# A Mamba block on one core: five of 32 drives from VectorE to GpSimd, with their decays in PSUM, the last feed-forward matmul as a step of its own, and state copies and transfers on other engines

**Trace summary.** How to read it: one execution, slowest core, us unless ns; L and a number is a source line. 1 busy time by engine, 2 the same in 40 slices (tenths; PEclk the granted TensorE clock), 3 DMA queues, 4 the chain that set the end, 5 groups by cost and what they waited for, 6 DMA issues and landing times.

```text
span 18079.6 us, 195402 instructions
## 1 busy us (share of the span) xinstructions
PE 14730.2 (81%) x32306; PEld 5519.8 (31%) x32306; DVE 17290.4 (96%) x19618; ACT 12172.7 (67%) x16084; POOL 13384.5 (74%) x14289
## 2 busy tenths in 40 slices
PE   1777888888888888888888888888888888888888
PEld 0332333333333333333333333333333333333332
DVE  8888999999999999999999999999999999999999
ACT  0113777777777777777777777777777777777776
POOL 0002888888888888888888888888888888888887
PEclk9898888898889888888888889888888888899988
DMA  4324888888888888888888888888888888888887
GB/s 173 113 109 153 281 282 278 282 280 283 280 283 282 282 282 281 279 279 280 280 281 280 283 278 284 278 282 282 281 280 281 282 281 280 279 284 283 285 277 259
DMA packets 1353745, 4807.92 MB, mean 266 GB/s; under 512 B 157016, under 2 KB 157536, under 8 KB 1337312
## 3 DMA queue, kind: packets, MB, share of 16 engines
q1 hardware_dynamic: 1256416, 4572.24, 74.7%
q10 hardware_dynamic: 79872, 168.09, 2.9%
q0 software_dynamic: 17408, 67.11, 1.0%
HBM read 4571.69 MB, written 167.77 MB: 262 GB/s over the span
## 4 chain that ended last, share of the span: by engine, by line
DVE 26%; issue 24%; ACT 21%; PE 16%; POOL 10%; DVEq 1%; ACTq 1%; DMA 1%; POOLq 0%; SPq 0%
DVE arena L1093 14%; ACT arena L619 8%; PE PS L829 7%; POOL arena L383 7%; DVE arena L1022 4%; DVE PS L1084 3%; PE PS L817 2%; PE PS L800 2%; POOL rlu L389 2%; PE PS L826 2%; ACT wlog L559 2%; PE PS L809 1%; ACT vab L557 1%; ACT L589 1%; ACT arena L589 1%
## 5 line engine op out<-in xcount | busy, mean ns | idle before, releaser
L383 POOL TENSOR_TENSOR arena<-arena 128x512 f32<-128x512 f32 x8192 | 10509.8, 1289 | 1343.3 <-DVE arena L1093 920.3
L1093 DVE TENSOR_TENSOR_SCAN arena<-arena,init,PS 128x512 f32<-128x512 f32 x8192 | 10446.4, 1275 | 0.2
L829 PE MATMUL PS<-arena,ident 128*128 128x512 f32 x16384 | 8185.1, 633 | 581.5 <-POOL arena L383 581.4
L619 ACT ACTIVATE arena<-dt,aneg 128x512 f32<-128x512 f32 x8192 | 5489.8, 713 | 1242.0 <-DVE arena L1093 1146.2
L1084 DVE TENSOR_TENSOR PS<-arena,PS 128x512 f32<-128x512 f32 x8192 | 5580.8, 681 | 114.6 <-DVE PS L1060 105.4
L829 PEld LDWEIGHTS PS<-arena,ident 128*128 128x128 f32 x16384 | 3172.1, 202 | 5507.5 <-issue 3740.5
L800 PE MATMUL PS<-yn,wfc 64*128 64x512 f32 x2048 | 1328.8, 975 | 1543.4 <-ACT arena L589 865.9
L377 POOL TENSOR_TENSOR init<-arena,keepc 128x2 f32<-128x2 f32 x4096 | 915.3, 223 | 1132.9 <-DVE arena L1093 1128.9
L356 POOL DMA_DIRECT2D x_scratch<-arena x64 | 48.4, 756 | 1577.1 <-DVEq L1026 1542.9
L716 PE MATMUL PS<-arena,dgw 128*128 128x512 f32 x2048 | 936.9, 618 | 316.6 <-DVE dgw L1008 169.7
L826 PE MATMUL PS<-xc,dgd 128*128 128x512 f32 x1024 | 896.5, 972 | 364.8 <-DVE yz L1101 364.8
(11 more groups left out here) (152 smaller groups left out, 13246.3 us busy)
## 6 DMA issues: line engine op xcount, KB each, us to landing
arena<-bc_scratch SPq DMA_DIRECT2D x8192, 512.0 KB, 5.0
xn<-xn ACTq DMA_DIRECT2D x512, 128.5 KB, 4.0
arena<-in_x SPq DMA_DIRECT2D x64, 1024.0 KB, 4.7
x_scratch<-arena POOLq DMA_DIRECT2D x64, 1024.0 KB, 4.6
xl<-x_scratch ACTq DMA_DIRECT2D x128, 512.0 KB, 7.1
arena<-x_scratch SPq DMA_DIRECT2D x128, 512.0 KB, 5.6
out_y<-fin SPq DMA_DIRECT2D x128, 512.0 KB, 6.0
arena<-in_x SPq DMA_DIRECT2D x48, 1152.0 KB, 5.0
```

The lines of the kernel that those rows point to most:

```text
L383: pool.tensor_tensor(prod[:, r, :], hst[:, r, :], crep[:, q % RING, :], ALU.mult).then_inc(q_prod, 1)
L619: act.activation(decay[:, q % DEEP, :], dt[:, j, c * T:(c + 1) * T], ACT.Exp, scale=aneg[:, n:n + 1]).then_inc(q_exp, 1)
L829: pe.matmul(PS[:, Y_BANK, :], ident[:, :], prod[:, q % DEEP, :], start=False, stop=(n == NS - 1), skip_group_check=True).then_inc(q_sum, 1)
L1093: dve.tensor_tensor_scan(hst[:, q % DEEP, :], decay[:, q % DEEP, :], PS[:, drive_bank(q), :], init[:, q:q + 1], ALU.mult, ALU.add).then_in ...
```

**Timings so far.**

| what | value |
|---|---|
| time, median of 3 runs | 18109.97 us (18104.19 to 18120.62) |
| the profiled execution | 18081.22 us, span 18079.6 us |
| busy: VectorE / GpSimd | 17290.4 us (96%) / 13384.5 us (74%) |
| busy: ScalarE / TensorE | 12172.7 us (67%) / 14730.2 us (81%) |
| one scan / one product on GpSimd | 1275 ns / 1289 ns, x8192 each |
| one drive / one decay | 681 ns / 713 ns, x8192 each |
| one state copy on GpSimd (init, L377) | 223 ns, x4096 |
| DMA moved | 4807.92 MB, 266 GB/s in the mean |

**Task.**

```python
# x: (4, 256, 128, 128) float32. Layer 0 (a dynamic 3x3 convolution) comes first; layer 1 is:
def mamba(x, ...):                                   # x: (16, 16384, 64), DI = 128, NS = 16
    xc, z = split(x @ W_in.T)
    xc = silu(causal_conv(xc, W_conv, 4) + b_conv)
    x_dbl = xc @ W_xproj.T
    dt = softplus(x_dbl[..., :4] @ W_dt.T + b_dt)
    Bm, Cm = x_dbl[..., 4:20], x_dbl[..., 20:]
    a  = exp(dt[..., None] * A)                      # the decay
    bx = dt[..., None] * Bm[:, :, None, :] * xc[..., None]   # the drive
    h  = a_t * h + b_t                               # the scan over 16384 positions
    y  = einsum('bdn,bn->bd', h, c_t)                # product with C and sum over 16 states
    return ((y + xc * D_par) * silu(z)) @ W_outp.T

ym = layernorm(mamba(xs), g_norm1, b_norm1)
ym = gelu(ym @ W_fc1.T + b_fc1) @ W_fc2.T + b_fc2 + skip_scale * xs
y  = silu(batchnorm(einsum('bchw,oc->bohw', ym, W_out)))
x  = x + y
```

**Change tried.** GpSimd makes the drives of the states at places 5, 8, 26, 28 and 30 of each 32 (ten of 64 a tile), in a ring of three SBUF buffers, five slots ahead. For that it keeps its own dt times x in SBUF, and the Exp of those ten writes its decay to the PSUM bank that the drive had, one slot ahead of the scan. The final states of a tile, two by two, are copied to `init` by ScalarE, two slots behind the scan, no longer by GpSimd. The fourth matmul of the first feed-forward product, which waits for the first GELU, stands at slot 23 and not behind the other three at slot 20; the second product moves from slot 24 to 26. The load of x, the shifts and the store of B and C are issued by SyncE between its own loads, no longer by ScalarE.

```diff
@@ -31,15 +31,22 @@
 RING, RGRP = 8, 2
 NGRP = RING // RGRP
 DEEP = 8
-LEAD_DRV, LEAD_EXP, LAG = 1, 6, 4
+LEAD_DRV, LEAD_EXP, LEAD_PEXP, LEAD_PDRV, LAG, LAG_INIT = 1, 6, 1, 5, 4, 2
+POOL_Q = (5, 8, 26, 28, 30)
+PBUF = 3
+S_PDU = (28, 6)
 DBANKS, DU_BANK, Y_BANK, W_BANK, V_BANK = 3, 3, 4, 5, 7
 
-F_Z, F_ZC, F_CONV, F_SILU, F_BC, F_BCC, F_STORE, F_DT, F_ABS, F_E, F_LN = 0, 1, 2, 7, 8, 9, 10, 10, 11, 12, 13
+F_Z, F_ZC, F_CONV, F_SILU, F_BC, F_BCC, F_DT, F_ABS, F_E, F_LN = 0, 1, 2, 7, 8, 9, 10, 11, 12, 13
 F_X1, F_X2, F_DTS = 12, 15, 18
 B_YZ, B_OUTP, B_YMC, B_YVAR, B_YRSTD, B_YN = LAG + 1, 9, 10, 11, 13, 19
-B_FC1, B_GELU, B_FC2, B_XI, B_XK = 20, 22, 24, 28, 29
-U_LOADX, U_HAT, U_MEAN, U_CEN, U_SQ, U_VAR, U_RSTD, U_XG, U_XN, U_SHIFT = 0, 3, 4, 5, 6, 7, 8, 12, 14, 15
+B_FC1, B_GELU, B_FC1L, B_FC2, B_XI, B_XK = 20, 22, 23, 26, 28, 29
+U_HAT, U_MEAN, U_CEN, U_SQ, U_VAR, U_RSTD, U_XG, U_XN = 3, 4, 5, 6, 7, 8, 12, 14
 U_XG1, U_WOUT, U_FIN, U_RES = 29, 29, 31, 1
+S_LOADX, S_STORE, S_SHIFT = 0, 22, (28, 40)
+
+
+ND, NPD = 2 * (NQ - len(POOL_Q)), 2 * len(POOL_Q)
 
 
 def exists(u):
@@ -52,6 +59,16 @@
 
 def last_of(u, j):
     return (u, 0) if j == 1 else (u - 1, 1)
+
+
+def on_pool(q):
+
+    return q % NQ in POOL_Q
+
+
+def before(q, pool=False):
+
+    return sum(on_pool(i) == pool for i in range(q))
 
 
 def drive_bank(q):
@@ -173,6 +190,8 @@
         bct = sb("bct", [2 * 2 * NS, T])
         yz = sb("yz", [P, 2, T])
         yn = sb("yn", [P, T])
+        dusb = sb("dusb", [P, T])
+        sdrv = sb("sdrv", [P, PBUF, T])
         ysq = sb("ysq", [P, T])
         wlog = sb("wlog", [P, 2 * T])
         sq = wlog[:, :].rearrange("p (j t) -> p j t", j=NJ)
@@ -290,9 +310,17 @@
                 if q % NQ == 0:
                     sp.wait_ge(p_bcst, 16 * (2 * u + j + 1))
                     sp.sem_inc(q_turn, 1)
-                for rep, loaded, used, w in ((brep, q_bload, q_drv, 0), (crep, q_cload, q_prod, 1)):
+                for rep, loaded, w in ((brep, q_bload, 0), (crep, q_cload, 1)):
                     if not (isinstance(u, int) and u == 0 and q < RING):
-                        sp.wait_ge(used, u * (2 * NQ) + (q - RING + RGRP))
+                        du, last = split_slot(q - RING + RGRP - 1)
+                        if w == 1:
+                            sp.wait_ge(q_prod, (u + du) * (2 * NQ) + last + 1)
+                        else:
+                            if any(not on_pool(i) for i in range(last - RGRP + 1, last + 1)):
+                                sp.wait_ge(q_drv, (u + du) * ND + before(last + 1))
+                            if any(on_pool(i) for i in range(last - RGRP + 1, last + 1)):
+                                sp.sem_inc(q_turn, 1)
+                                sp.wait_ge(q_pdrv, (u + du) * NPD + before(last + 1, True))
                     sp.dma_start(rep[:, r * RGRP:(r + 1) * RGRP, :].rearrange("p r t -> p (r t)"),
                                  bcd[j, c, w, n:n + RGRP, :].rearrange("(a r) t -> a (r t)", a=1).to_broadcast(
                                      [P, RGRP * T])).then_inc(loaded[r], 16)
@@ -307,24 +335,63 @@
                 sp.dma_start(outv[bass.ds(b, 1), :, :, bass.ds(t * T, T)].rearrange("b p j t -> p b j t"),
...
+            def beside(u, g):
+
+                slot = g * RGRP
+                if exists(u + 1):
+                    if slot == S_LOADX:
+                        load_x(u + 1)
+                    for j in range(NJ):
+                        if slot == S_SHIFT[j]:
+                            shift(u + 1, j)
+                for j in range(2):
+                    fu, fj = next_of(u, j)
+                    if slot == j * NQ + S_STORE and exists(fu):
+                        bc_store(fu, fj)
+
             def turn(b, t, v):
                 load_res(v)
-                for g in range(late):
+                for g in range(whole):
                     load_bc(v + 1, g)
-                store_out(b, t, v)
-                for g in range(late, whole):
-                    load_bc(v + 1, g)
-
+                    beside(v + 1, g)
+                    if g == late:
+                        store_out(b, t, v)
+
+            load_x(0)
+            shift(0, 0)
+            bc_store(0, 0)
+            shift(0, 1)
             for g in range(whole):
                 load_bc(0, g)
+                beside(0, g)
             with sp.Fori(0, NB - 1) as b:
                 with sp.Fori(0, UPB) as t:
                     turn(b, t, sp.snap(b * UPB + t))
-            with sp.Fori(0, UPB - 1) as t:
+            with sp.Fori(0, UPB - 2) as t:
                 turn(NB - 1, t, sp.snap(t + (NB - 1) * UPB))
+            turn(NB - 1, UPB - 2, NU - 2)
             load_res(NU - 1)
             store_out(NB - 1, UPB - 1, NU - 1)
             sp.wait_ge(u_out, 16 * (NU + 1))
@@ -362,25 +429,34 @@
             pool.sem_inc(u_res, 1)
             pool.sem_inc(u_out, 16)
 
-            def keep_flag(u):
-
-                wait(pool, q_prod, u * (2 * NQ))
-                pool.sem_inc(s_keep, 1)
-                pool.tensor_copy(keepc[:, :], keep[:, bass.ds(u, 1)]).then_inc(s_keep, 1)
-                pool.wait_ge(s_keep, 2 * u + 2)
-
             def product(u, q):
                 g = u * (2 * NQ) + q
                 r = q % DEEP
                 pool.wait_ge(q_scan, g + 1)
-                if q % 2 == 1:
-                    pool.tensor_tensor(init[:, q - 1:q + 1], hst[:, r - 1:r + 1, T - 1:T].rearrange("p r a -> p (r a)"),
-                                       keepc[:, :].to_broadcast([P, 2]), ALU.mult)
                 if q % RGRP == 0:
                     pool.wait_ge(q_cload[q // RGRP % NGRP], 16 * (2 * NQ // RING * u + q // RING + 1))
                 if not (isinstance(u, int) and u == 0 and q < DEEP):
                     pool.wait_ge(q_sum, g - (DEEP - 1))
                 pool.tensor_tensor(prod[:, r, :], hst[:, r, :], crep[:, q % RING, :], ALU.mult).then_inc(q_prod, 1)
+
+            def pool_du(u, j, c):
+                t = slice(c * T, (c + 1) * T)
+                pool.wait_ge(p_dts, 2 * (2 * u + j) + c + 1)
+                pool.wait_ge(p_silu, 2 * u + j + 1)
+                wait(pool, q_pdrv, (2 * u + j) * (NPD // 2) + (before(NS, True) if c else 0))
+                pool.tensor_tensor(dusb[:, :], dt[:, j, t], xc[:, j, t], ALU.mult).then_inc(q_pdu, 1)
+
+            def pool_drive(u, q):
+
+                c, j = q // NS % 2, q // NQ
+                k = before(q, True)
+                pool.wait_ge(q_pdu, 2 * (2 * u + j) + c + 1)
+                pool.wait_ge(q_bload[q // RGRP % NGRP], 16 * (2 * NQ // RING * u + q // RING + 1))
+                if not (isinstance(u, int) and u == 0 and k < PBUF):
+                    du, p = split_slot(([i - 2 * NQ for i in range(2 * NQ) if on_pool(i)]
+                                        + [i for i in range(2 * NQ) if on_pool(i)])[k + NPD - PBUF])
+                    pool.wait_ge(q_scan, (u + du) * (2 * NQ) + p + 1)
+                pool.tensor_tensor(sdrv[:, k % PBUF, :], brep[:, q % RING, :], dusb[:, :], ALU.mult).then_inc(q_pdrv, 1)
 
             def relu_plus_e(u, j, c):
                 s = 2 * u + j
@@ -410,13 +486,18 @@
                 ins.then_inc(u_res, 1)
 
             def emit(u):
-                if exists(u):
-                    keep_flag(u)
                 for j in range(2):
                     fu, fj = next_of(u, j)
                     for s in range(NQ):
                         if exists(u):
                             product(u, j * NQ + s)
+                        du, q = split_slot(j * NQ + s + LEAD_PDRV)
+                        if on_pool(q) and exists(u + du):
+                            pool_drive(u + du, q)
+                        if s == S_PDU[0] and exists(fu):
+                            pool_du(fu, fj, 0)
+                        if s == S_PDU[1] and exists(u):
+                            pool_du(u, j, 1)
                         for c in range(2):
                             if s == F_X1 + c and exists(fu):
                                 relu_plus_e(fu, fj, c)
...
@@ -619,17 +680,44 @@
                 act.activation(decay[:, q % DEEP, :], dt[:, j, c * T:(c + 1) * T], ACT.Exp,
                                scale=aneg[:, n:n + 1]).then_inc(q_exp, 1)
 
+            def pool_decay(u, q):
+
+                g = u * (2 * NQ) + q
+                n, c, j = q % NS, q // NS % 2, q // NQ
+                if not (isinstance(u, int) and u == 0 and q < bank_before(q)):
+                    act.wait_ge(q_scan, g - (bank_before(q) - 1))
+                act.activation(PS[:, drive_bank(q), :], dt[:, j, c * T:(c + 1) * T], ACT.Exp,
+                               scale=aneg[:, n:n + 1]).then_inc(q_pexp, 1)
+
+            def carry(u, q):
+
+                g = u * (2 * NQ) + q
+                r = q % DEEP
+                if q == 1:
+                    wait(act, q_init, u * NQ)
+                    act.activation(keepc[:, :], keep[:, bass.ds(u, 1)], ACT.Copy).then_inc(s_keep, 1)
```

(83 more changed lines are left out.)

**Predicted.** VectorE was taken to set the pace at 128.2 us a tile; 5.8 and 3.1 us saved, 2.7 us given back, net 6.2 us x 128 = 790 us: 18110 - 790 = 17320 us, range 17000 to 17850 us.

**After the run.** New time over old: 1.0469, so slower.

| | before | after |
|---|---|---|
| time, median | 18107.08 us | 18959.99 us (18950.0 to 18966.23) |
| ratio | 1 | 1.0469, 95% interval 1.0451 to 1.0488 |
| one tile, by scans in 4000 us | 128.2 us | 134.8 us |
| VectorE busy in 4000 us | 3873.14 us | 3587.53 us |
| GpSimd busy in 4000 us | 3249.05 us | 3419.72 us |

The change made the kernel 4.7% slower. A tile grew by 6.6 us, which over 128 tiles is 845 us, nearly all of the 853 us. VectorE has less to do and stands still more.

What follows compares the result with a forecast made beforehand.

Steps and rivals of the forecast that it cites:

- ten drives leave VectorE: VectorE, long stage: moving 10 drives per tile to GpSimd saves 0.58 us each, 5.8 us a tile.
- wait for the second feed-forward product: VectorE's 3.1 us wait per tile: nearly all comes back, as TensorE adds products during the first GELU.
- scans that wait for a late PSUM decay: VectorE's scans: 2.7 us per tile given back in all, for late PSUM decays and GpSimd's load together.
- GpSimd's work: GpSimd: 18 us of added operations less 7 us of state copies raise about 104 to about 115 us a tile.
- a decay behind the two GELUs: ScalarE, scan 26: decay issued one slot ahead stands behind both GELUs; about 3 us lost in that half, less the split's saving.
- The rival that I gave for a slower kernel: Scans wait 1 us at each of ten positions, 3.1 us not recovered: 540 us more, 18650 us; slower given 0.11.

**Why the prediction was wrong.**

The change moved ten of 64 drives a tile from VectorE to GpSimd, those of places 5, 8, 26, 28 and 30 of the 32 scans in each half of a tile. Their decays, which ScalarE writes to PSUM, are made one slot ahead of the scan. The change also made the last matmul of the first feed-forward product, which waits for the first GELU, a step of its own three slots later (the split). I forecast 17320 us, a tile 6.2 us shorter; measured were 18959.99 us against 18107.08 us, a tile 6.6 us longer.

The main cause is that ScalarE's decay for place 26, the first of those places behind the two GELUs, comes late. In each half of a tile VectorE waits for it, 9.2 us a tile, 1180 us over 128 tiles, which is more than the 742 us that the moved drives save. The second cause is that VectorE's loop body had grown from 338 to 392 instructions, and in every tile VectorE stood still behind the loop's branch while packets came on the instruction queue: 3.5 us a tile, 450 us. By VectorE's rows, per tile:

| term | forecast | measured |
|---|---|---|
| ten drives leave VectorE | -5.8 us | -5.8 us, at 0.58 us each from a drive's start to its scan's |
| wait for the second feed-forward product | -3.1 us | -3.1 us |
| scans that wait for a late PSUM decay | +2.7 us, with all of GpSimd's load | +9.2 us (273.1 us in 29.7 tiles), all at place 26 |
| the gap where the loop turns | none | +3.5 us (103.3 us in 29.7 tiles) |
| VectorE's operations with two SBUF inputs take longer | none | +2.6 us |
| other scans wait for the state copies | none | +0.3 us |
| tile | -6.2 us | +6.7 us; by the count of scans +6.6 us |

- Right: a drive is worth 0.58 us of VectorE's time, and the scans with a decay in PSUM are not slower for it (1274 ns against 1267 ns). Right too: the split takes away the wait for the second feed-forward product. With no drives on GpSimd, and with fewer waits on VectorE so that its loop is short again, the rest of the change took 17881.31 us, 1.2% faster than the kernel before, and VectorE waited 5 us in 4000 for that product where it had waited 98. And GpSimd's work is 115 us a tile as forecast (3419.72 us in 29.7 tiles); its drives for place 26 were done at least 3.5 us before the scan took them.
- Wrong, the step that turned the sum: I said that a decay behind the two GELUs would be late by about 3 us in one half, "less what the split saves", and took 2.7 us a tile. The split does not shorten that stretch, it lengthens it, in both halves: the waits were 5.2 us in the first half and 3.9 us in the second. TensorE is in order, and the last matmul moved from slot 20, where TensorE waited idle for the first GELU, to slot 23, behind the skip term and the sums of four products. ScalarE now waited 5.4 us between its GELUs (321.0 us in 59 halves) and not 2.2 us. With that matmul alone put back, the wait was 2.2 us again and VectorE's waits for the decay were 2.4 us in the first half and 0.3 us in the second, 2.7 us a tile: what I had forecast, but without the split. The time then was still 18778.91 us, as the feed-forward wait came back with 3.8 us a tile: the split helps one path by what it takes from the other. With place 26 alone given back to VectorE the kernel took 18510.72 us, 449 us less; half of the wait, 4.6 us a tile, moved to place 28, now the first behind the GELUs.
- Missed: the gap where the loop turns. 80 semaphore increments put into VectorE's loop of the kernel before, 48 more instructions a tile and no work on data, made that one take 18668.59 us, with 4.1 us a tile of such waiting and five packets a tile on the instruction queue. Without any drives on GpSimd, but with a body of 373 instructions, the kernel took 18508.6 us, 2.3% slower than before. With the gap removed, by fewer waits on VectorE (355 instructions), the kernel with all five places took 18584.33 us. That is still 2.6% slower than before, with late scans of 8.9 us a tile, and 703 us slower than the same kernel without the five places. So the five places are enough to make the change slower. That the gap alone would make it so, with the drives' saving kept, is not shown: by the table the tile would then be about 2.5 us shorter than before, an estimate.
- Missed: VectorE's operations with both inputs in SBUF take longer with GpSimd's new load. Those are dt times x and the scaled x; they took 1215 and 1162 ns after, 783 and 730 ns before, together 2.6 us a tile. In the two kernels with no drives on GpSimd they took 785 and 806 ns with the long loop and 815 and 948 ns with the short one, so part of it stays without those drives. What they cost in time, no run shows by itself.
- The rival that I gave for a slower kernel, 18650 us, had waits of 1 us at each of the ten positions. In fact all of the waiting was at place 26, 273.1 us in 60 waits, 4.6 us each; and the 3.1 us of the feed-forward wait, which it had as lost, were recovered. It had the direction right, but not the way.

**What to carry to other kernels.**

An operation that is moved off the pacing engine is worth its price only if what it now waits for is early: before moving one, ask how far ahead its inputs are made, and what the engine that makes them has just before them in its in-order program. The decays six slots ahead absorbed the GELUs' stretch on ScalarE, 7.1 us long before the change; the one a single slot ahead did not. Splitting a step to free one engine can move the wait to whoever needs the later part. And a wait that ends with "issue" once an iteration, with packets on the instruction queue, came here with the length of the loop's body and not with the work: look at that queue's count in both profiles before explaining the rest.

**What the runs showed of the hardware.**

**A longer loop body can cost a wait for instructions in each iteration.** The instruction queue moved 39 packets in the kernel before and 668 in the kernel after, and VectorE's gap where its loop turns went with them in every run: a gap of 3.3 to 4.1 us a tile and at least 666 packets in five kernels, no gap and at most 42 packets in three. The Trainium skill, Runtime: NRT & Kernel Launch, Instruction fetch mechanics, says that a taken branch whose target isn't in the window of loaded pages forces the page to be fetched before the engine can go on; the trace agrees in kind, as VectorE's next instruction comes 4.3 us behind the loop's branch (9089.55 and 9093.82 us in the kernel after). The bodies without the gap ran 338 and 355 instructions a tile on VectorE, those with it 373 to 392; where between the limit lies isn't settled here.

**A VectorE operation with two SBUF inputs lasted through three operations of GpSimd.** Timeline of the kernel after at the end of a tile:

```profile
9084.60 1.29 POOL L447 TENSOR_TENSOR dusb<-dt,xc 128x512 f32<-128x512 f32 x1
...
9084.89 4.00 DVE L1146 TENSOR_TENSOR PS<-dt,xc 128x512 f32<-128x512 f32 x1
...
9085.82 2.50 POOL L440 TENSOR_TENSOR arena<-arena 128x512 f32<-128x512 f32 x2
...
9091.09 1.27 POOL L440 TENSOR_TENSOR arena<-arena 128x512 f32<-128x512 f32 x1 [2.76 <-DVE arena L1187]
```

dt times x takes 666 ns at least and 672 ns in the median of the kernel after, here 4.00 us: it ends at 9088.89, 0.57 us after GpSimd's three operations end at 9088.32. The Trainium skill, SBUF — State Buffer, Who interferes with whom, says that a VectorE instruction with two SBUF inputs contends with a GpSimd instruction that reads SBUF, and that the later one is blocked until the first finishes. The contention agrees with this trace; but here the wait lasted through three GpSimd operations that followed each other closely, not one. The scans of the change keep one input in PSUM, and were not slowed.
